# First group's v from the fp32 numbers, with new places for the splits of Wv and of the first x

**Trace summary.** The page is one execution under the profiler, slowest core; times in us unless marked ns, Lnnn a source line. Parts: engine busy times, 40 slices in busy tenths (PEclk is TensorE's granted clock), DMA queues, the critical chain, the costliest instruction groups (busy, mean ns, idle before and its releaser), DMA issues.

```text
span 2624.6 us, 63194 instructions
## 1 busy us (share of the span) xinstructions
PE 2566.9 (98%) x20811; PEld 1389.6 (53%) x20811; DVE 2063.9 (79%) x6465; ACT 1374.7 (52%) x3284; POOL 1374.0 (52%) x1292
## 2 busy tenths in 40 slices
PE   4999999999999999999999999999999999999997
PEld 2455555555555555555555555555555555555554
DVE  7878787877787877788787878777878778787866
ACT  2555455555455554555554555554555545555544
POOL 1455544555545555445555445555455554455553
PEclk9999999999999999999999999999999999999998
DMA  7335554445554455554455544455544555544532
GB/s 194 94 111 151 158 157 127 126 143 158 157 146 130 124 146 157 157 145 117 132 152 158 157 131 122 143 158 157 146 132 121 147 157 156 145 108 136 157 130 97
DMA packets 581734, 370.13 MB, mean 141 GB/s; under 512 B 400128, under 2 KB 523008, under 8 KB 581440
## 3 DMA queue, kind: packets, MB, share of 16 engines
q1 hardware_dynamic: 581264, 365.77, 49.8%
q0 software_dynamic: 176, 0.40, 0.1%
HBM read 216.14 MB, written 149.95 MB: 139 GB/s over the span
## 4 chain that ended last, share of the span: by engine, by line
PE 96%; DVE 3%; ACT 1%; issue 0%; DMA 0%; POOL 0%; SPq 0%; DVEq 0%; POOLq 0%; ACTq 0%
PE proj_ps L550 19%; PE proj_ps L551 19%; PE proj_ps L552 19%; PE proj_ps L568 9%; PE proj_ps L570 9%; PE proj_ps L569 9%; PE score_ps L583 6%; PE attn_ps L620 2%; PE attn_ps L622 2%; PE attn_ps L621 2%; DVE w_lo L821 0%; DVE w_max L816 0%; DMA x_in<-in_x_dram 0%; DVE w_raw L1031 0%; DVE v_max L816 0%
## 5 line engine op out<-in xcount | busy, mean ns | idle before, releaser
L481 POOL TENSOR_TENSOR q_lo<-qk,q_hi 128x512 f16<-128x512 f32 x192 | 221.9, 1156 | 752.6 <-ACT q_hi L697 752.5
L495 POOL TENSOR_TENSOR w_raw<-w_raw 128x512 f16<-128x512 f32 x380 | 431.6, 1157 | 205.7 <-ACT w_raw L742 205.7
L734 ACT ACTIVATE w_raw<-w_raw,lifted 128x128 f32<-128x128 f32 x1536 | 490.7, 390 | 12.4
L1031 DVE CUSTOM_DVE_ANT_0 w_raw<-score_ps,mask,s_back 128x128 f32<-128x128 f32 x1536 | 431.5, 346 | 40.0 <-PE score_ps L583 35.9
L697 ACT ACTIVATE q_hi<-qk 128x512 f16<-128x512 f32 x192 | 121.0, 630 | 641.3 <-DVE qk L996 641.3
L550 PE MATMUL proj_ps<-xT_even,w_hi 128*128 128x512 f16 x1152 | 438.0, 380 | 10.0 <-DVE w_lo L821 10.0
L551 PE MATMUL proj_ps<-xT_even,w_hi 128*128 128x512 f16 x1152 | 438.1, 380 | 0.0
L552 PE MATMUL proj_ps<-xT_even,w_lo 128*128 128x512 f16 x1152 | 437.8, 380 | 0.0
L550 PE MATMUL proj_ps<-w_raw,w_hi 128*128 128x512 f16 x1152 | 436.7, 379 | 0.0
L552 PE MATMUL proj_ps<-w_raw,w_lo 128*128 128x512 f16 x1152 | 436.6, 379 | 0.0
L551 PE MATMUL proj_ps<-w_raw,w_hi 128*128 128x512 f16 x1152 | 436.5, 379 | 0.0
(11 more groups left out here) (125 smaller groups left out, 5197.2 us busy)
## 6 DMA issues: line engine op xcount, KB each, us to landing
p_moved<-w_raw SPq DMA_DIRECT2D x760, 128.0 KB, 2.3
w_raw<-p_moved SPq DMA_DIRECT2D x190, 512.0 KB, 3.3
x_in<-in_x_dram SPq DMA_DIRECT2D x128, 384.0 KB, 6.2
y_even<-in_x_dram SPq DMA_DIRECT2D x16, 1536.0 KB, 9.2
w_raw<-in_x_dram SPq DMA_DIRECT2D x16, 1536.0 KB, 8.4
out_dram<-y_even SPq DMA_DIRECT2D x16, 1536.0 KB, 7.0
out_dram<-w_raw SPq DMA_DIRECT2D x15, 1536.0 KB, 8.5
adj_in<-in_adj_dram SPq DMA_DIRECT2D x32, 256.0 KB, 3.5
```

Source lines behind the costliest of these rows:

```text
L481: pool.tensor_tensor(lo[:, hp % 2, :], qk32[:, is_k, :], hi[:, hp % 2, :], ALU.subtract).then_inc(qk_ready, 1)
L495: pool.tensor_tensor(lo, p_turned[:, :, half, :, :], hi, ALU.subtract).then_inc(pT_split, 1)
L734: done = act.activation(probs_of(i, hp, half, g), probs_of(i, hp, half, g), ACT.Exp, bias=lifted[:, at:at + 1], scale=-1.0)
L1031: done = dve.tensor_tensor_reduce(probs_of(i, hp, half, g), score_ps[half][:, rows].rearrange("p (j b) -> p j b", b=BLOCK), mask[:, i.pari ...
```

**Old kernel.**

- time, median of 3: 2626.41 us (2625.72 to 2627.29)
- profiled execution: 2626.43 us, span 2624.6 us
- TensorE busy, VectorE busy: 2566.9 us (98%), 2063.9 us (79%)
- ScalarE busy, GpSimd busy: 1374.7 us (52%), 1374.0 us (52%)

**Reference program.**

```python
q = _split_heads(x @ Wq + bq); k = _split_heads(x @ Wk + bk); v = _split_heads(x @ Wv + bv)
scores = einsum('bhqd,bhkd->bhqk', q, k) / sqrt(64) + beta * adj
scores = where(adj > 0, scores, -9e15)
out = einsum('bhqk,bhkd->bhqd', softmax(scores), v)
x = _layernorm(x + out)
```

**Change tried.** The first group's eight v tiles are made ahead of its q and k, straight from fp32: x is turned as before, ScalarE copies it unscaled out of PSUM, and one fp32 matmul of 128x384 for each of the six chunks takes the place of three fp16 ones; the scale is put on when v is split. The first x gets its upper piece and a scaled fp32 copy from ScalarE, and its lower piece from GpSimd. The pieces of Wv, needed only from the second group on, are rounded and scaled on ScalarE after the last v tile and get their lower pieces on GpSimd, four ahead of the first stage and two in the second. The maxima of Wq and Wk stand between the splits of v. The first graph of x and Wv are loaded before the other three graphs, and y after the first x is split. In the first group k is treated ahead of the probabilities. The loop over the other groups does the same work as before.

```diff
+    FIRST_V = [(g, v_half) for g in range(GB) for v_half in range(2)]
+    FIRST_X_BANKS = 3
...
-        return i.count(TILES, FIRST_TILES + k + 1 + more)
+        return i.count(TILES, k + 1 + more)
+    def v_at(i, tile):
+        return FIRST_V.index(tile) if i is START else V_AT[tile]
+    def qk_at(i, hp, is_k):
+        return len(FIRST_V) + 2 * hp + is_k if i is START else (K_AT if is_k else Q_AT)[hp]
...
+        x_up = y_even[:, :, :].rearrange("p g d -> p (g d)").rearrange("p (c r) -> p c r", r=ROWS)
...
+        V_ORDER = [1, 2, 0, 3, 4, 5]
...
+                if g == 0:
+                    for n in range(C):
+                        load_piece(W_V, n)
             for n in range(C):
                 load_piece(W_Q, n)
                 load_piece(W_K, n)
                 if n == 0:
                     sp.dma_start(adj_in[:, :, :], adj_g[0]).then_inc(adj_loaded, 16)
-                    sp.dma_start(y[0], x_g[0]).then_inc(y_loaded, 16)
-            sp.wait_ge(proj_ready, FIRST_TILES)
+            wait_alone(sp, xt_ready, 2 * GB)
+            wait_alone(sp, x_step, 4)
             load_x(1)
+            sp.wait_ge(x_first_split, C)
+            sp.dma_start(y[0], x_g[0]).then_inc(y_loaded, 16)
...
+            def v_piece_rest(nth):
+                n = V_ORDER[nth]
+                pool.wait_ge(wv_rounded, nth + 1)
+                pool.tensor_tensor(piece_to(w_lo, W_V, n), piece(W_V, n), piece_to(w_hi, W_V, n),
+                                   ALU.subtract).then_inc(wv_split, 1)
+            def first_x_rest(c):
+                pool.wait_ge(x_first_rounded, c + 1)
+                pool.tensor_tensor(xT_even[:, 1, c, :], x_up[:, c, :], xT_even[:, 0, c, :],
+                                   ALU.subtract).then_inc(x_first_split, 1)
...
+                    k_ahead = first or (last and hp == PAIRS - 1)
+                    if 1 <= hp < 3 and not first:
                         fill_y(i, range(2 * hp - 2, 2 * hp))
                     qk_rest(i, hp, 0)
                     if summed:
                         for half in range(2):
                             add_to_y(*summed, half)
-                    if last and hp == PAIRS - 1:
+                    if k_ahead:
                         qk_rest(i, hp, 1)
...
+            for c in range(C):
+                first_x_rest(c)
+            for nth in range(4):
+                v_piece_rest(nth)
...
+            def project_first_v(g, halves_of_v):
+                for v_half in halves_of_v:
+                    since(pe, proj_free, FIRST_V.index((g, v_half)) + 1 - BANKS)
+                for c in range(C):
+                    if g == 0:
+                        pe.wait_ge(w_loaded[slot(W_V, c)], 16)
+                    if c % (C // 2) == 0:
+                        pe.wait_ge(xt_out, 2 * g + c // (C // 2) + 1)
+                    for v_half in halves_of_v:
+                        done = pe.matmul(ps_of(START, FIRST_V.index((g, v_half)))[:, :VH],
+                                         x_turned[:, c, g * N:(g + 1) * N],
+                                         w_raw[:, slot(W_V, c), v_half * VH:(v_half + 1) * VH],
+                                         start=c == 0, stop=c == C - 1)
+                        if c == C - 1:
+                            done.then_inc(proj_ready, 1)
...
+            def transpose_first_x(g):
+                pe.wait_ge(x_first[g], 16)
+                for x_half in range(2):
+                    n = 2 * g + x_half
+                    since(pe, xt_out, n + 1 - FIRST_X_BANKS)
+                    for j in range(C // 2):
+                        c = x_half * (C // 2) + j
+                        done = pe.transpose(xt_ps(n)[:, j * N:(j + 1) * N], x_in[:, g, c * P:(c + 1) * P], ident[:, :])
+                    done.then_inc(xt_ready, 1)
...
-                for tile in V_TILES[hp]:
-                    project_v(i, tile, first)
-                if hp == 1 and first:
-                    pe.wait_ge(w_step, OTHERS_SCALED - 3)
-                    pe.matmul(attn_ps[0][:, :2 * P], ones_b[:, :], diag[:, 0:2, :].rearrange("p a b -> p (a b)"),
-                              start=True, stop=True).then_inc(w_spread, 1)
+                if not first:
+                    for tile in V_TILES[hp]:
+                        project_v(i, tile)
...
+            pe.wait_ge(ident_ready, 1)
+            transpose_first_x(0)
+            project_first_v(0, range(2))
+            transpose_first_x(1)
+            pe.wait_ge(pool_set, 2)
+            spread_w(V_SCALED - 3, [1])
+            project_first_v(1, [0])
+            spread_x(START)
+            transpose_first_x(2)
+            project_first_v(1, [1])
+            transpose_first_x(3)
+            project_first_v(2, [0])
+            spread_w(PAIR_0_SCALED - 3, range(4))
+            project_first_v(2, [1])
+            project_first_v(3, [0])
+            project_first_v(3, [1])
...
+            def round_v_piece(n):
+                act.wait_ge(proj_ready, len(FIRST_V))
+                by = w_scale[:, OF_V:OF_V + 1]
+                act.activation(piece_to(w_hi, W_V, n), piece(W_V, n), ACT.Copy, scale=by)
+                act.activation(piece(W_V, n), piece(W_V, n), ACT.Copy, scale=by).then_inc(wv_rounded, 1)
...
-                               ACT.Copy, scale=DOWN).then_inc(v_hi_ready, 1)
+                               ACT.Copy, scale=v_by[:, 0:1] if i is START else DOWN).then_inc(v_hi_ready, 1)
...
+            def first_x_out(g):
+                for x_half in range(2):
+                    n = 2 * g + x_half
+                    act.wait_ge(xt_ready, n + 1)
+                    act.activation(x_turned[:, x_half * C // 2:(x_half + 1) * C // 2, g * N:(g + 1) * N],
+                                   xt_ps(n)[:, :XH].rearrange("p (c n) -> p c n", n=N), ACT.Copy).then_inc(xt_out, 1)
+            def first_x_scaled(c):
+                if c == 0:
+                act.wait_ge(xt_out, 2 * GB)
+                act.activation(x_up[:, c, :], x_turned[:, c, :], ACT.Copy, scale=x_scale[:, 0:1])
+                act.activation(xT_even[:, 0, c, :], x_turned[:, c, :], ACT.Copy,
+                               scale=x_scale[:, 0:1]).then_inc(x_first_rounded, 1)
...
+            for g in range(GB):
+                first_x_out(g)
+            for n in range(3):
+                v_rounded(START, FIRST_V[n])
+            first_x_scaled(0)
+            first_x_scaled(1)
+            v_rounded(START, FIRST_V[3])
+            first_x_scaled(2)
+            first_x_scaled(3)
+            v_rounded(START, FIRST_V[4])
+            first_x_scaled(4)
+            first_x_scaled(5)
+            v_rounded(START, FIRST_V[5])
+            for n in range(6, 8):
+                v_rounded(START, FIRST_V[n])
+            for nth in range(2):
+                round_v_piece(V_ORDER[nth])
+            round_piece(W_Q, 1)
+            round_piece(W_K, 1)
+            for nth in range(2, 4):
+                round_v_piece(V_ORDER[nth])
...
-            def first_x_rest(n, tile):
-                i, ps = START, proj_ps[n % BANKS]
-                dve.wait_ge(x_hi_ready, n + 1)
-                g, x_half = tile
-                chunks = slice(x_half * C // 2, (x_half + 1) * C // 2)
-                rows = slice(g * N, (g + 1) * N)
-                dve.scalar_tensor_tensor(xT[i.parity][:, 1, chunks, rows],
-                                         ps[:, :XH].rearrange("p (c n) -> p c n", n=N), x_scale[:, 0:1],
-                                         xT[i.parity][:, 0, chunks, rows], ALU.mult,
-                                         ALU.subtract).then_inc(proj_free, 1)
 
...
+                if first and 2 <= hp < PAIRS - 1:
+                    split_piece(W_Q, hp + 1)
+                    split_piece(W_K, hp + 1)
...
             dve.wait_ge(pool_set, 2)
-            for g in range(GB):
+            dve.wait_ge(x_first[0], 16)
+            x_tops(START, [0])
+            v_power()
+            for g in range(1, 3):
                 dve.wait_ge(x_first[g], 16)
                 x_tops(START, [g])
+            scales_of(5, 1, slice(0, 1), w_spread_ps(1))
+            dve.wait_ge(x_first[3], 16)
+            x_tops(START, [3])
             x_power(START)
+            piece_max(w_top[:, 1:2], W_Q, 0)
             dve.wait_ge(x_spread, 1)
             x_scale_of(START)
-            for n, tile in enumerate(FIRST_X):
-                first_x_rest(n, tile)
-            weights_scale_v()
-            for n in range(C):
-                split_piece(W_V, n)
-            weights_scale_pair_0()
+            dve.wait_ge(x_step, X_STEPS)
+            v_constant(START)
+            piece_max(w_top[:, 2:3], W_K, 0)
+            v_rest(START, FIRST_V[0])
+            v_rest(START, FIRST_V[1])
+            pair_0_power()
+            v_rest(START, FIRST_V[2])
+            for w in (W_Q, W_K):
+                other_max(w, 1)
+            scales_of(12, 2, slice(1, 5), w_spread_ps(4))
+            v_rest(START, FIRST_V[3])
```

(131 more changed lines are left out.)

105 lines of the change are left out of this document (45 added, 60 removed).

**After the run.** The kernel needs nearly the same time, 0.26% less.

The kernel takes 2619.60 us (2618.29 to 2620.53, nine runs) against 2626.06 us before: ratio 0.9974, 95% interval 0.9964 to 0.9983. It is 6.5 us faster; the prediction had said 11.

A forecast was written before the change was run, and what follows sets the result against it. TensorE was taken as the limit over the whole span, but idle 39.3 us in the first 120 us. Idle saved and work added gave -21 + 9.5, about -11.5 us, plus a little from the clock: 2615 us, range 2608 to 2622.

The forecast's parts named there:

- The step by which VectorE's chain sheds 15 to 22 us: Until about 115 us: VectorE loses Wv's six splits (7.3 us), eight of first x (4.7 us) and waits; first q about 53 us.
- The step by which TensorE's idle time falls from 39 to 18 us: First 120 us: v needs no scale or split, other tiles fill waits for scales; idle falls from 39 to about 18 us.
- The step of less idle time less added work: First 120 us: time moves by idle time saved less TensorE work added, -21 + 9.5, about -11.5 us.
- the price of the fp32 matmuls: First group's v: 0.64 to 0.72 us per fp32 matmul of 384 columns, 48 take 31 to 35 us, replacing 23.0 us of fp16.
- A little from the clock: Between 50 and 80 us, where the clock was granted at 0.83 to 0.96: a little extra gain, no size given.
- The rival of a slower kernel: First stages: ScalarE's twelve more copies and GpSimd keep idle at 35 us or more, TensorE adds 10; about 2632 us; slower 0.05.

**Why the time fell by 6.5 us and not by 11.**

- **The main cause.** The change makes the first group's early stages shorter, not the way to them. The q of the first pair of heads was taken out of PSUM at 61.98 instead of 60.40 us, that of the third 13.5 instead of 20.9 us behind it, and that of the last 42.2 instead of 42.1 us behind the third. From there on both kernels need the same 2,500 to 2,501 us. In the 13.5 us VectorE splits the weights of the third pair a stage earlier, with less waiting for ScalarE (1.52 instead of 2.71 us) and less time lost beside GpSimd (2.1 us less); three maxima of the next x (2.6 us) and two splits of v (0.9 us) are gone from there. It takes both the earlier splits and the rest of the change. With the rest but the splits at their old places the kernel took 2639.7 us, 13 us more than before, with 28.7 us of TensorE waiting for lower pieces. With the splits moved alone, in the kernel before, it took 2623.6 us, 3 us less. The shares inside the rest, such as of treating k ahead of the probabilities and of the later addition to y, were not tried one by one. One part of the rest costs time, and which is open: with the splits moved alone, the last pair's q came 39.3 us behind the third's, in the changed kernel 42.2 us.
- **The time lies in the forecast range (2608 to 2622 us), but partly by luck.** The forecast was a fall of 11 us, with the first q 7 us earlier and the stages behind it gaining more, as they hold no v. The first q came 1.6 us later. The stages behind it gained 7.2 us, but all of it ahead of the third pair's q, and of that only 0.9 us is seen to come from v.
- **The step by which VectorE's chain sheds 15 to 22 us, so that the first q comes at about 53 us, failed.** It came at 61.98 us. What stood ahead of the first q and went was 16.6 us: the splits of Wv (5.7 us) and of x (4.7 us) and the waits before them and before v (1.0, 2.0 and 3.3 us). The forecast had 7.3 us for the first, by a mean that holds slower splits beside GpSimd, and up to 6.7 us for a wait of which 1.0 us stood there. More than that came back, and the sum had none of it: all eight splits of v are ahead of the first q, 4.8 instead of 1.1 us; three maxima of the next x were moved there (2.7 us); VectorE waits 4.46 us for the first v tile's upper piece, since ScalarE first copies out all of x; and about 8 us are lost beside GpSimd, 5.3 of them in four operations on two or four numbers. With GpSimd's lower pieces of Wv cut to a twelfth, the first q came at 55.77 us and the kernel took 2612.6 us, 7.0 us less. So the move of Wv's splits to GpSimd gives back about what it saves.
- **The step by which TensorE's idle time falls from 39 to 18 us was off in size.** It fell to 22.4 us: 24.9 us were gained before 60 us, more than the whole forecast, and 8.1 us were lost between 60 and 120 us. The stages hold less TensorE work without v but wait for the same chain through ScalarE, VectorE and GpSimd: with five sixths of v of three graphs left out of the old kernel, 14.6 us of TensorE's work, it took 2627.4 us, no less than before, at a slightly lower granted clock (0.93 instead of 0.97 from 62 to 140 us).
- **The step of less idle time less added work is bookkeeping, not a cause.** It comes out in the trace (16.8 us less idle, 10.1 us more busy), and the price of the fp32 matmuls was right: 18 of them take 11.77 us, 0.65 each, and all 48 took 34.2 us, where 31 to 35 were forecast. But work of TensorE counts only where something waits for it. Leaving out 19.4 us of the fp32 v work brought 6.8 us. The first q came 6.4 us earlier, 3.8 of them because v stood ahead of the last transposes of x, for which ScalarE waits, and 2.6 because two small VectorE operations no longer met GpSimd. The Trainium skill (FP8 and Floating Point Precision, TensorE Precision Notes) gives fp32 four passes through the array; 0.65 us against 0.16 for a fp16 matmul of 384 columns agrees.
- **The order of the loads was missing from the sum.** With x's four graphs loaded ahead of Wv again the kernel took 2624.9 us, 5.3 us more: the first v tiles then wait 5.7 us for Wv, start at 11.10 instead of 5.52 us, and everything behind them keeps that delay. Without it most of the gain is gone.
- **"A little from the clock" came only in part.** The granted clock was 1.00 between 60 and 80 us, where it had been 0.87 and 0.83, but 0.83 between 50 and 60 us, where it had been 0.96, and 0.83 and 0.91 between 80 and 120 us, where it had been 1.00. Over the first 120 us it was 0.94 instead of 0.97. No run isolates what that cost.
- **The rival of a slower kernel** through ScalarE and GpSimd holding up the first stages named engines that do cost time here, GpSimd above all, by way of VectorE; it had the idle time at 35 us or more, and it was 22.4 us. ScalarE had sixteen more copies of that kind ahead of its first exponential, not twelve, and yet this exponential ran at 70.5 us, against 70.1 before.

**What to carry to other kernels.**

An engine that is not the longest can still be the one to ask: before work is taken off TensorE or put ahead, leave it out once, and see whether the end moves. When work that filled TensorE's waits moves away, what it waited for must come earlier too, or the waits stay and the clock falls behind them: with v gone from the stages and the weights' splits left late, this kernel was 13 us slower than before. A long GpSimd operation put beside a chain of tiny VectorE ones cost this chain the rest of its own length each time, so such work belongs where VectorE does what doesn't meet it, or isn't on the path.

**What the runs showed of the hardware.**

- A VectorE operation on two or four numbers in a lane took 1.35 to 1.68 us instead of 0.16 to 0.34 when GpSimd was in a 1.65 us operation, and ended with it within 0.05 us. Reciprocals of one or two numbers in the same stretch took 0.15 to 0.17 us, as ever. So did an operation on one number in a lane at 72.31 us, inside GpSimd's addition to y, with 0.15 us. The splits of two pieces with both tensors in SBUF took 2.84 us beside GpSimd and 1.95 us without it. By the Trainium skill (SBUF — State Buffer, Who interferes with whom), VectorE and GpSimd share a pair of ports that one of them holds for a whole instruction, and a VectorE instruction wants it when it has two SBUF inputs or runs in a two-port mode; the common end of the two operations agrees with that. Both sides can lose: GpSimd's addition to y took 5.00 us beside VectorE's splits and 3.58 us elsewhere.
- TensorE's granted clock fell from its upper to its lower level (2.4 to 1.2 GHz) behind idle times of a few us. The engine sat idle for 2.3 us from 47.6 us; from 50.9 to 54.3 us the granted clock was 0.50, and matmuls of 512 columns followed each other by 0.43 instead of 0.22 us. In the kernel with v ahead but the weights' splits late, TensorE waited 28.7 us for lower pieces and the granted clock was 0.76 from 62 to 140 us, against 0.93 in the changed one. There the clock was on the path: behind a wait of 5.96 us the 18 matmuls of one q took 5.9 instead of 3.7 us, and VectorE waited 3.58 us for them.
